# A gated-attention and feed-forward layer: the merge of the own products placed ahead of the scores on VectorE, the read of their diagonal behind both

## The chip, the cores and the metric

One core of one Trainium2 chip runs the whole program. The metric is device time in microseconds (us) of one execution, as the median of several runs. The engines are TensorE (PE, with its weight loads as PEld), VectorE (DVE), ScalarE (ACT), GpSimd (POOL) and SyncE (SP, here only the issuer of transfers).

## The reference, cut to what matters

The layer has a layer norm, a gated slot attention over 16 heads and 8 sequences of 256 tokens, and then a feed-forward part with packed 4-bit weights. The change lies in the attention, whose core is a recurrence over tokens for each head:

```
gt = exp(g_t); bw = b_t * w_t
Sk = Sk * gt[None, :] + k_t[:, None] * bw[None, :]
Sv = Sv * gt[:, None] + bw[:, None] * v_t[None, :]
a  = softmax((q_t @ Sk) * SCALE)
o_t = a @ Sv
```

The kernel computes it without the recurrence, as causal products of queries with keys inside blocks of 128 tokens, cut into seven levels of halves (1, 2, 4 ... 64 tokens) and one level between neighbouring blocks, each level with its own decay factors. The product of a token with itself, the diagonal, is a case of its own.

## The kernel before, in words

A *tile* is one head and 512 tokens (two sequences, four blocks of 128). There are 64 tiles, four for each of the 16 heads. All engines run the same software pipeline: in one *step* an engine does its share of up to four tiles at once, called `a` (the newest), `b`, `c` and `d` (the oldest), so each tile takes four steps to pass. The four steps of the first head are written out, the four steps of the other heads are the body of a loop (`run`, lines 372 to 382), and the order of the work within a step is written out by hand for each engine. Semaphores alone tie the engines together. SP's queue loads the weights of the next head; no transfer is issued by the lines that the change touches.

What happens around the change, for a tile T:

- PE forms the own products of keys and queries (four 128x128 blocks) into the PSUM bank `sbk` (line 1124). ACT scales them into `a_own` (lines 889 to 892, semaphore `own_read`). Blocks 2 and 3 of `a_own` belong to the same token pairs as blocks 0 and 1, mirrored, and DVE *merges* blocks 0 and 1 into the strictly lower triangle of blocks 2 and 3 with one predicated copy, whose mask is `below` (line 725, semaphore `merged`). DVE also reads the diagonal of all four blocks by four multiplications with the identity that sum along the row (line 720, tile `prods`, result `alpha`). In the code before, the diagonal is read first, the merge waits until it is read, and both stand at the very end of the step, where T is tile `a`.
- In the next step T is tile `b`. POOL waits for `merged` and then cuts the merged blocks into the seven levels with two large multiplications (line 505, called here the first and the second *cut*; `a_lev`). Behind them in POOL's order stand `r` (line 527), the weighting of the exponentials (line 514, `eP`) and the growth of the decay factors (lines 494 and 497). PE needs the levels for its score products (line 998).
- DVE collects the eight score products of tile `b` in `sT` (lines 588 to 603). PE turns `sT` into `sbk` (line 1028) once ACT has read the own products of tile `a` out of the same bank (`own_read`, line 1024). DVE then forms the scores (line 694, with `alpha`), their maximum (698) and its negative (700), for which ACT's exponentials wait (line 918). Next come `og` (706) and `den_eps` (709) of tile `c`; PE's sums of line 1051 need `den_eps`. Then follow diagonal and merge of tile `a`.
- The next step of DVE opens with two taps of the value convolution (line 581; the first needs ACT's scaled copy of line 780, which ACT makes behind its exponentials), then `ms` (lines 632 and 633), which waits for PE's sums of squares (line 1052), then a third tap, the four `prods` of the exponentials (line 642), `mix_own` (647), a memset (652), and the sums into the residual (661).

```python
for ch in range(NC):                                   # line 719
    last = dve.scalar_tensor_tensor(prods[:, ch, :], a_own[:, ch, :], 1.0, ident[:, :],
                                    ALU.mult, ALU.mult, accum_out=alpha[:, a.u % 2, ch:ch + 1])
last.then_inc(alpha_ready, 1)
```

Of the kernel before, what the change touches and what calls it, by code (L numbers as in the profile page):

```python
# [26 lines left out]
U32 = mybir.dt.uint32  # L27
# [4 lines left out]
P = 128  # L32
# [6 lines left out]
NS = TT // SEQ  # L39
# [10 lines left out]
def at_least(eng, sem, count):  # L50

    if not isinstance(count, int) or count > 0:
        eng.wait_ge(sem, count)
# [146 lines left out]
def attention(nc, sem, norm, args):  # L200
# [5 lines left out]
    with ctx:  # L206
        def sb(name, shape, dt=F32):
            return ctx.enter_context(nc.sbuf_tensor(name, shape, dt))

        def bank(name):  # L210
# [16 lines left out]
        below = sb("below", [P, P])  # L227
# [26 lines left out]
        a_own = sb("a_own", [P, NC, P])  # L254
# [38 lines left out]
        same_ready, masks_ready = sem("same_ready"), sem("masks_ready")  # L293
# [9 lines left out]
        merged, anti_zero = sem("merged"), sem("anti_zero")  # L303
        tok_full, tok_read, wss_ready, rho0_ready, rho1_ready, rho_ready = sem("tok_full"), sem("tok_read"), sem("wss_ready"), sem("rho0_ready"), sem("rho1_ready"), sem("rho_ready")
        vt_full, vt_read = sem("vt_full"), sem("vt_read")
        own_full, own_read = sem("own_full"), sem("own_read")
# [4 lines left out]
        alpha_ready, scores_ready, own_mix_ready, diag_done = (  # L311
            sem(n) for n in ("alpha_ready", "scores_ready", "own_mix_ready", "diag_done"))
# [3 lines left out]
        mix_full, mix_read, mix_seen = (sem(n) for n in ("mix_full", "mix_read", "mix_seen"))  # L316
# [4 lines left out]
        def walk(ap, offset, *dims):  # L321
            return bass.AP(tensor=ap.tensor, offset=ap.offset + offset,
                           ap=[list(ap.ap[0])] + [list(d) for d in dims])
# [60 lines left out]
        with nc.Block() as block:  # L384
# [176 lines left out]
            def _(dve):  # L561
# [4 lines left out]
                def step(dve, a, b, c, d):  # L566
                    def tap_back(a, n, back):

                        if a is None:
                            return  # L570
                        if back == 1:
                            at_least(dve, tap_done, a.times(4, n + 1))
                        else:
                            at_least(dve, conv_done, a.times(12, 3 * n + back - 1))
                        if n == W:
                            dst = walk(conv[:, n, :], back, (SEQ - back, NS), (1, SEQ - back))
                            src = walk(pj[n % 2][:, :], 0, (SEQ + back, NS), (1, SEQ - back))
                        else:
                            dst = walk(conv[:, n, :], 0, (SEQ + back, NS), (1, SEQ - back))
                            src = walk(pj[n % 2][:, :], back, (SEQ - back, NS), (1, SEQ - back))  # L580
                        dve.scalar_tensor_tensor(dst, src, taps[:, n, KW - 1 - back:KW - back], dst,  # L581
                                                 ALU.mult, ALU.add).then_inc(conv_done, 1)

                    def score(k):

                        at_least(dve, x_full, b.times(LV, k + 1))
                        if k == 0:
                            dve.tensor_tensor(picked(sT[:, :], 0), packed(xb[0][:, 0:SEQ], 0), right(b, 0), ALU.mult
                                              ).then_inc(x_read, 1)
                            return  # L590
                        if k >= 3:
                            at_least(dve, add_done, b.times(LV, k - 2))
                        dve.tensor_tensor(packed(part[:, k % 2, :], k), packed(xb[0][:, 0:SEQ], k), right(b, k), ALU.mult  # L593
                                          ).then_inc(x_read, 1)

                    def add(k):
                        at_least(dve, x_read, b.times(LV, k + 1))
                        if k == 1:
                            at_least(dve, zero_done, b.times(1, 1))
                        else:  # L600
                            at_least(dve, add_done, b.times(LV, k - 1))
                        dve.tensor_tensor(picked(sT[:, :], k), picked(sT[:, :], k), packed(part[:, k % 2, :], k), ALU.add  # L602
                                          ).then_inc(add_done, 2 if k == 7 else 1)

                    def mix(k):

                        at_least(dve, mix_full, c.times(LV, k + 1))
                        if k < 7:
                            if k == 0:
                                at_least(dve, diag_done, c.times(1, 1))  # L610
                            else:
                                at_least(dve, mix_read, c.times(LV, k))
                            dve.sem_inc(mix_seen, 1)
                            dve.copy_predicated(picked(mix_own[:, :, :].rearrange("p c q -> p (c q)"), k),  # L614
                                                mask_all(k).bitcast(U32), packed(xb[1][:, 0:SEQ], k)
                                                ).then_inc(mix_read, 1)
                        else:
                            dve.tensor_copy(mix_next[:, :, :].rearrange("p s t -> p (s t)"), xb[1][:, 0:SEQ]
                                            ).then_inc(mix_read, 1)
# [49 lines left out]
                    for k in range(LV):  # L669
                        if b is not None:  # L670
                            score(k)
                            if k >= 2:
                                add(k - 1)
                            if k == LV - 1:
                                add(k)
                        if c is not None:
                            mix(k)
                        if k == 3 and a is not None:
                            at_least(dve, wss_ready, a.times(1, 1))
                            at_least(dve, rho1_ready, a.times(1))  # L680
                            dve.tensor_scalar(rho0[:, :], wss[:, :], 1e-6, None, ALU.add).then_inc(rho0_ready, 1)
                        for n, back in taps_after.get(k, ()):
                            if back == 1 and a is not None and a.u == 0:
                                dve.wait_ge(taps_in[n], a.times(4, 16))
                            tap_back(a, n, back)
                        if k == 0 and norm_ahead(a):
                            norm.vector_scale(dve, a.u + 1)
                    if b is not None:

                        at_least(dve, s_full, b.times(1, 1))  # L690
                        at_least(dve, alpha_ready, b.times(1, 1))
                        at_least(dve, exp_done, b.times(1))
                        for ch in range(NC):
                            last = dve.scalar_tensor_tensor(scores[:, ch, :], w_tok[:, b.u % 2, ch, :], alpha[:, b.u % 2, ch:ch + 1],
                                                            sbk[:, ch * P:(ch + 1) * P], ALU.mult, ALU.add)
                        last.then_inc(scores_ready, 1)
                        at_least(dve, scores_ready, b.times(1, 1))
                        dve.tensor_reduce(top[:, :], scores[:, :, :], AX.X, ALU.max).then_inc(top_ready, 1)
                        at_least(dve, top_ready, b.times(1, 1))
                        dve.tensor_scalar(neg_top[:, :], top[:, :], -SCALE, None, ALU.mult).then_inc(negtop_ready, 1)  # L700
# [11 lines left out]
                    if a is not None:  # L712

                        at_least(dve, own_mix_ready, b.times(1) if b is not None else 0)
                        at_least(dve, scores_ready, a.times(1, -1))
                        if isinstance(a.g, int) and a.u == 0:
                            dve.wait_ge(masks_ready, 9)
                        at_least(dve, own_read, a.times(1, 1))
                        for ch in range(NC):
                            last = dve.scalar_tensor_tensor(prods[:, ch, :], a_own[:, ch, :], 1.0, ident[:, :],  # L720
                                                            ALU.mult, ALU.mult, accum_out=alpha[:, a.u % 2, ch:ch + 1])
                        last.then_inc(alpha_ready, 1)
                        at_least(dve, alpha_ready, a.times(1, 1))
                        dve.sem_inc(mix_seen, 1)
                        dve.copy_predicated(a_own[:, 2:4, :], walk(below[:, :], 0, (0, NS), (1, P)).bitcast(U32),  # L725
                                            a_own[:, 0:2, :]).then_inc(merged, 1)

                run(step)(dve)

# [717 lines left out]
```

## Time and profile before

| | us |
|---|---|
| median of 3 runs (lowest to highest) | 2526.16 (2525.09 to 2526.91) |
| the profiled execution | 2530.08 |
| its span, first to last instruction | 2528.4 |
| busy in the span: PE, DVE, ACT, POOL | 2159.9, 1839.7, 1654.3, 1448.8 |

The span is what the trace covers; 1.7 us of the execution lie around it. Busy time is summed over the whole program. The attention takes some 2100 us of the span, and the feed-forward part the rest. In lists of the trace, each row gives the start and the length of an instruction, its engine and line, what it writes and reads, and in brackets the idle time of the engine ahead of it with the instruction that ended it; "issue" there is time in which the engine waited for nothing that the trace shows.

### The profile page before, as it was taken

How to read it: one execution, taken by the hardware profiler on the slowest of the kernel's cores; microseconds unless marked ns; L12 is line 12 of the kernel's file. 1: busy time of each engine (PE TensorE's matmuls, PEld its weight loads, DVE VectorE, ACT ScalarE, POOL GpSimd, SP SyncE). 2: the span in 40 equal slices, each digit the busy share in tenths (PEclk: the TensorE clock that was granted, in tenths of full speed). 3: DMA queues.
4: the chain of work that ended last, by engine and by line, in shares of the span. 5: the costliest groups of instructions: out<-in, count | busy, mean ns of one | idle time of the engine just before them, and what ended most of it. 6: DMA issues, size and time to landing. Idle time of an engine off the chain costs nothing. (4 is left out here: it accounts for less than half of the span.)

```text
span 2528.4 us, 45486 instructions
## 1 busy us (share of the span) xinstructions
PE 2159.9 (85%) x11776; PEld 1593.3 (63%) x11776; DVE 1839.7 (73%) x4684; ACT 1654.3 (65%) x3953; POOL 1448.8 (57%) x1780
## 2 busy tenths in 40 slices
PE   6888888888888888888888888888888884889999
PEld 3666666666666666666666666666666663455555
DVE  4788888888888888888888888888888885641121
ACT  4777777777777777777777777777777762321111
POOL 4567676767666666666666676767666662110000
PEclk8999999999999999999999999999999995899999
DMA  1000000000000000000000000000000002000000
GB/s 51 4 8 8 8 6 8 5 9 5 9 4 10 4 11 4 11 4 11 4 11 4 11 4 11 4 11 4 11 4 11 4 1 53 1 9 1 8 9 9
DMA packets 50609, 22.42 MB, mean 9 GB/s; under 512 B 18656, under 2 KB 50144, under 8 KB 50400
## 3 DMA queue, kind: packets, MB, share of 16 engines
q1 hardware_dynamic: 50400, 20.55, 3.1%
q14 instruction: 190, 1.56, 0.2%
q8 instruction: 19, 0.31, 0.1%
HBM read 18.44 MB, written 2.10 MB: 8 GB/s over the span
## 5 line engine op out<-in xcount | busy, mean ns | idle before, releaser
L581 DVE SCALAR_TENSOR_TENSOR conv<-pj,taps,conv 128x510 f32<-128x510 f32 (+2 forms) x768 | 578.5, 753 | 65.1 <-issue 32.9
L494 POOL TENSOR_TENSOR scan<-halves,scan 128x256 f32<-128x256 f32 x448 | 324.8, 725 | 410.0 <-ACT halves L770 410.0
L998 PE MATMUL xb<-a_lev,lT 128*128 128x128 f32 x1792 | 298.1, 289 | 174.1 <-DVE part L593 99.8
L998 PEld LDWEIGHTS xb<-a_lev,lT 128*128 128x128 f32 x1792 | 240.9, 191 | 295.4 <-issue 215.3
L966 PE MATMUL pj<-normT,w_in 128*128 128x512 f32 x768 | 375.2, 612 | 42.5 <-DVE conv L581 42.5
L505 POOL TENSOR_TENSOR a_lev<-a_own,masks 128x768 f32<-128x768 f32 (+1 forms) x128 | 264.8, 2090 | 226.5 <-DVE a_own L725 226.5
L514 POOL TENSOR_TENSOR eP<-eT,halves 128x256 f32<-128x256 f32 x448 | 348.0, 783 | 0.2 <-ACT eT L820 0.2
L1017 PE MATMUL xb<-eP,halves 128*128 128x128 f32 x1792 | 295.3, 288 | 38.2 <-POOL eP L514 22.4
L614 DVE COPY_PREDICATED mix_own<-masks,xb 128x256 f32<-128x256 uint32 x448 | 270.8, 604 | 57.3 <-PE xb L1017 57.1
L497 POOL TENSOR_TENSOR scan<-halves 128x256 f32<-128x256 f32 x448 | 310.6, 693 | 0.0
L770 ACT ACTIVATE halves<-scan 128x512 f32<-128x512 f32 x448 | 299.3, 668 | 0.0
L780 ACT ACTIVATE conv<-pj,taps 128x512 f32<-128x512 f32 x256 | 175.0, 684 | 175.7 <-PE pj L966 89.1
L1017 PEld LDWEIGHTS xb<-eP,halves 128*128 128x128 f32 x1792 | 236.9, 192 | 73.0 <-issue 33.0
L966 PEld LDWEIGHTS pj<-normT,w_in 128*128 128x128 f32 x768 | 133.2, 193 | 151.9 <-issue 100.5
L1306 DVE TENSOR_TENSOR inter<-gelu,ffn 128x512 f32<-128x512 f32 x64 | 43.9, 687 | 250.2 <-PE ffn L1389 213.4
L593 DVE TENSOR_TENSOR part<-xb,halves 128x256 f32<-128x256 f32 x384 | 160.5, 418 | 82.5 <-PE xb L998 82.5
L800 ACT ACTIVATE lT<-lb 128x256 f32<-128x256 f32 x512 | 193.8, 378 | 39.5 <-PE lb L982 34.9
L602 DVE TENSOR_TENSOR sT<-sT,part 128x256 f32<-128x256 f32 x448 | 203.8, 455 | 8.7
L1351 ACT ACTIVATE gelu<-ffn 128x512 f32<-128x512 f32 x64 | 38.1, 595 | 241.2 <-PE ffn L1379 241.1
L982 PE MATMUL lb<-ident,halves 128*128 128x128 f32 x896 | 172.3, 274 | 1.4 <-DVE ms L633 1.0
L755 ACT ACT_TABLE_LOAD x128 | 164.2, 1283 | 2.2
L890 ACT ACTIVATE a_own<-sbk,rho 128x128 f32<-128x128 f32 x256 | 73.2, 368 | 102.7 <-PE sbk L1124 101.5
(159 smaller groups left out, 4567.0 us busy)
## 6 DMA issues: line engine op xcount, KB each, us to landing
w_in<-in_L_attn_Ww SPq DMA_DIRECT2D x16, 128.0 KB, 2.2
w_in<-in_L_attn_Wk SPq DMA_DIRECT2D x16, 128.0 KB, 2.2
w_in<-in_L_attn_Wq SPq DMA_DIRECT2D x16, 128.0 KB, 2.3
w_in<-in_L_attn_Wv SPq DMA_DIRECT2D x16, 128.0 KB, 2.3
wo_raw<-in_L_attn_Wo SPq DMA_DIRECT2D x16, 128.0 KB, 2.0
out<-resid SPq DMA_DIRECT2D x4, 512.0 KB, 3.0
resid<-in_L_attn_hidden_states SPq DMA_DIRECT2D x1, 1536.0 KB, 8.2
wf<-in_L_attn_Wf SPq DMA_DIRECT2D x16, 64.0 KB, 1.9
```

The source lines that it names most:

```text
L494: pool.tensor_tensor(walk(line, 0, (2 * h, P // h), (TT + h, 2), (1, h)), packed(half(i, k)[:, 0:SEQ], k), walk(line, h, (2 * h, P // h), ...
L497: pool.tensor_tensor(walk(line, SEQ, (2 * h, P // h), (TT + h, 2), (1, h)), packed(half(i, k)[:, SEQ:TT], k), walk(half(i, k), 2 * h - 1, ...
L505: pool.tensor_tensor(walk(a_lev[:, low], 0, (NS * P, n), (1, NS * P)), walk(a_own[:, 2], 0, (0, n), (1, NS * P)), walk(masks[:, low, 0], 0 ...
L514: pool.tensor_tensor(packed(eP[:, k, :], k), picked(eT[:, :], k), right(c, k), ALU.mult).then_inc(ep_done, 1)
L581: dve.scalar_tensor_tensor(dst, src, taps[:, n, KW - 1 - back:KW - back], dst, ALU.mult, ALU.add).then_inc(conv_done, 1)
L602: dve.tensor_tensor(picked(sT[:, :], k), picked(sT[:, :], k), packed(part[:, k % 2, :], k), ALU.add).then_inc(add_done, 2 if k == 7 else 1)
L614: dve.copy_predicated(picked(mix_own[:, :, :].rearrange("p c q -> p (c q)"), k), mask_all(k).bitcast(U32), packed(xb[1][:, 0:SEQ], k)).the ...
L770: act.activation(packed(half(i, k), k), moved(i, k), ACT.Copy).then_inc(keep_done, 2 if k == 6 else 1)
L800: act.activation(lT[:, k % 3].rearrange("p c m -> p (c m)"), lb[:, 0:NS * P], ACT.Copy).then_inc(lev_read, 1)
L966: last = pe.matmul(pj[n % 2][:, :], w_in[:, n, k, :], normT[:, k, cols(a.u, TT)], start=(k == 0), stop=(k == KT - 1))
L998: last = pe.matmul(xb[0][:, cols(n)], lT[:, k % 3, n, :], a_lev[:, k, n, :], start=True, stop=True)
L1017: last = pe.matmul(xb[1][:, cols(n)], left(c, k, n if k < 7 else 1 - n), eP[:, k, cols(n)], start=True, stop=True)
```

## The change

The merge moves from behind the diagonal, at the end of DVE's step, to a place between the collecting of the score products and the scores. The diagonal stays at the end and now waits for the merge. The merge no longer waits for the diagonal. It writes only below the diagonal, so the values read are the same. No other engine's code is changed.

```diff
+                    if a is not None:
+                        if isinstance(a.g, int) and a.u == 0:
+                            dve.wait_ge(masks_ready, 9)
+                        at_least(dve, own_read, a.times(1, 1))
+                        dve.sem_inc(mix_seen, 1)
+                        dve.copy_predicated(a_own[:, 2:4, :], walk(below[:, :], 0, (0, NS), (1, P)).bitcast(U32),
+                                            a_own[:, 0:2, :]).then_inc(merged, 1)
                     if b is not None:
                         at_least(dve, s_full, b.times(1, 1))
...
                         at_least(dve, scores_ready, a.times(1, -1))
-                        if isinstance(a.g, int) and a.u == 0:
-                            dve.wait_ge(masks_ready, 9)
-                        at_least(dve, own_read, a.times(1, 1))
+                        at_least(dve, merged, a.times(1, 1))
                         for ch in range(NC):
                             last = dve.scalar_tensor_tensor(prods[:, ch, :], a_own[:, ch, :], 1.0, ident[:, :],
                                                             ALU.mult, ALU.mult, accum_out=alpha[:, a.u % 2, ch:ch + 1])
                         last.then_inc(alpha_ready, 1)
-                        at_least(dve, alpha_ready, a.times(1, 1))
-                        dve.sem_inc(mix_seen, 1)
-                        dve.copy_predicated(a_own[:, 2:4, :], walk(below[:, :], 0, (0, NS), (1, P)).bitcast(U32),
-                                            a_own[:, 0:2, :]).then_inc(merged, 1)
```

## Rows read from the trace of the kernel before

**Rows 1.** Waits, whole span: who waited for whom, us in total, times, longest.

```profile
POOL a_lev L505 <- DVE a_own L725: 226.5, 62, 4.6
DVE scores L694 <- PE sbk L1028: 28.0, 64, 0.8
...
DVE ms L632 <- PE lb L1052: 29.5, 47, 0.7
```

**Rows 2.** Timeline of DVE, one ordinary step: start, us, engine, line, operation, idle.

```profile
1007.39 0.42 DVE L618 COPY mix_next<-xb 128x256 f32<-128x256 f32 x1
1008.23 1.12 DVE L694 SCALAR_TENSOR_TENSOR scores<-w_tok,alpha,sbk 128x128 f32<-128x128 f32 x4 [0.42 <-PE sbk L1028]
...
1010.11 0.17 DVE L700 TENSOR_SCALAR neg_top<-top 128x4 f32<-128x4 f32 x1
...
1010.89 0.15 DVE L709 SCALAR_TENSOR_TENSOR den_eps<-den 128x4 f32<-128x4 f32 x1
1010.96 0.29 DVE L720 SCALAR_TENSOR_TENSOR prods<-a_own,ident 128x128 f32<-128x128 f32 x1
...
1011.81 0.08 DVE L720 DVE_READ_ACCUMULATOR prods<-a_own,ident 128x1 f32 x1
1012.04 0.45 DVE L725 COPY_PREDICATED a_own<-below,a_own 128x256 f32<-128x256 uint32 x1 [0.15 <-DVE prods L720]
1012.57 1.53 DVE L581 SCALAR_TENSOR_TENSOR conv<-pj,taps,conv 128x510 f32<-128x510 f32 x2
1014.72 0.16 DVE L632 SCALAR_TENSOR_TENSOR ms<-lb,den_eps 128x2 f32<-128x2 f32 x1 [0.62 <-PE lb L1052]
```

**Rows 3.** The same timeline of DVE further on, behind ms.

```profile
1015.54 1.41 DVE L642 SCALAR_TENSOR_TENSOR prods<-e,w_tok 128x128 f32<-128x128 f32 x1
...
1017.51 0.07 DVE L642 DVE_READ_ACCUMULATOR prods<-e,w_tok 128x1 f32 x1
...
1018.62 0.42 DVE L661 SCALAR_TENSOR_TENSOR resid<-xb,r,resid 128x256 f32<-128x256 f32 x1
```

**Rows 4.** Timeline of POOL, the same ordinary step.

```profile
1007.58 0.72 POOL L494 TENSOR_TENSOR scan<-halves,scan 128x256 f32<-128x256 f32 x1 [1.74 <-ACT halves L770]
1008.26 0.72 POOL L497 TENSOR_TENSOR scan<-halves 128x256 f32<-128x256 f32 x1
1012.65 4.14 POOL L505 TENSOR_TENSOR a_lev<-a_own,masks 128x768 f32<-128x768 f32 x2 [3.66 <-DVE a_own L725]
```

**Rows 5.** Timeline of ACT, the same step: its copy behind the exponentials.

```profile
1011.87 0.67 ACT L780 ACTIVATE conv<-pj,taps 128x512 f32<-128x512 f32 x1
```

**Rows 6.** Timeline of PE, the same step: its sums take den_eps.

```profile
1013.23 0.28 PE L1051 MATMUL lb<-den_eps,anti 128*128 128x1 f32 x2
```

**Rows 7.** Timeline of DVE in the first steps, a cut on POOL beside it.

```profile
86.72 2.42 DVE L642 SCALAR_TENSOR_TENSOR prods<-e,w_tok 128x128 f32<-128x128 f32 x1
```

**Rows 8.** Timeline of POOL in the first steps.

```profile
84.83 4.15 POOL L505 TENSOR_TENSOR a_lev<-a_own,masks 128x768 f32<-128x768 f32 x2
```

**Rows 9.** Timeline of DVE at an edge of the loop over heads.

```profile
1043.41 0.45 DVE L725 COPY_PREDICATED a_own<-below,a_own 128x256 f32<-128x256 uint32 x1 [0.15 <-DVE prods L720]
1046.54 1.53 DVE L581 SCALAR_TENSOR_TENSOR conv<-pj,taps,conv 128x510 f32<-128x510 f32 x2 [2.68 <-issue]
1047.98 0.15 DVE L632 SCALAR_TENSOR_TENSOR ms<-lb,den_eps 128x2 f32<-128x2 f32 x1
...
1049.40 0.88 DVE L642 SCALAR_TENSOR_TENSOR prods<-e,w_tok 128x128 f32<-128x128 f32 x1
...
1051.68 0.42 DVE L661 SCALAR_TENSOR_TENSOR resid<-xb,r,resid 128x256 f32<-128x256 f32 x1
```

**Rows 10.** Timeline of POOL at the same edge.

```profile
1044.04 4.12 POOL L505 TENSOR_TENSOR a_lev<-a_own,masks 128x768 f32<-128x768 f32 x2 [3.69 <-DVE a_own L725]
...
1049.35 0.79 POOL L514 TENSOR_TENSOR eP<-eT,halves 128x256 f32<-128x256 f32 x1
```

**Rows 11.** Source view of line 136, a tensor_scalar over four columns: least, median, longest ns.

```profile
L136 DVE TENSOR_SCALAR var_eps<-moments x8: 170/170/584, 6.3 to 2421.6; 128x4 f32<-128x4 f32 x8
```

## The prediction on record

> **What bounds the kernel now.** I read the list of waits first, then the timeline of each engine through one ordinary step of the attention and through one edge of the loop over heads. The list shows the wait at which the change aims: POOL's first cut sits idle for the merge 62 times, 226.5 us in total, or 3.65 us a step [rows 1]. Idle time counts only where its end decides something, so the timelines come next. In the ordinary step POOL has finished line 497 at 1008.98, and its two cuts run from 1012.65 to 1016.79 [rows 4]. What needs the cuts does not press: PE's first level product goes into a bank that DVE's residual sums still read, and these come at 1018.62 [rows 3], 1.8 us behind the cuts.
>
> DVE is the engine that sets the step. Behind `sT` it copies (until 1007.81), waits 0.42 us for PE's turned scores (64 times, 28.0 us in all), and then runs almost without a pause through scores, maximum, `og`, `den_eps`, diagonal and merge [rows 1, 2]. The convolution taps follow directly at 1012.57, and then DVE waits 0.62 us for PE's sums of squares before `ms` at 1014.72 [rows 2]. That wait occurs 47 times [rows 1]: the ordinary steps. From `ms` on, DVE runs again to the residual sums at 1018.62 [rows 3], and every later wait of its step is for PE work that DVE's own convolution taps released. So the length of a step is set by two stretches: up to `ms`, where PE has the last word by 0.62 us, and behind `ms`, where DVE has it.
>
> One row in the second stretch matters most. The first of the four products of line 642 takes 1.41 us and ends at 1016.95, 0.16 us behind POOL's second cut [rows 3, 4]. The same instruction form takes 0.29 us for the diagonal, while POOL is idle [rows 2]. In the first steps one of them takes 2.42 us, beginning at 86.72 in the middle of the two cuts and ending at 89.14, 0.16 us behind their end at 88.98 [rows 7, 8]. A product with both operands in SBUF that meets a cut is held until that cut ends; one that gets through between the two cuts leaves the next one held for the whole second cut.
>
> **The change part by part.** *The merge ahead of the scores* falls into the 0.42 us that DVE waits anyway. PE may turn the scores only after `own_read`, so the new wait for `own_read` cannot end later than the wait for the turned scores behind it; scores, maximum and the exponentials queue behind it and lose nothing by it. The merge asks for its turn at 1007.81, while line 494 runs on POOL until 1008.30 [rows 2, 4]. It reads `below` and `a_own`, both in SBUF, as the products of line 642 do; no row shows a merge with POOL busy. Not held, it ends at 1008.26 (0.45 us); held as line 642 is, at 1008.62 (0.16 us behind POOL, and 0.16 us for twice the columns, as 0.45 to 0.29 in [rows 2]). I take held, since the operands are of the same kind. The scores then start up to 0.4 us late. `neg_top` (0.17 us) may also be held by the first cut; its nearest row, another four-column tensor_scalar, ranges from 0.17 to 0.58 us [rows 11]. ACT's copy for the first tap, which stands behind the exponentials and ends at 1012.54 [rows 5], is then up to 0.8 us later, at 1013.3. That is hidden, because DVE does not come to the tap before 1014.2, as follows.
>
> *POOL's cuts* start when merge and line 497 are done: at 1008.98, or, if the merge pushes line 497 back, near 1009.25. Their 4.14 us then end between 1013.12 and 1013.4; I take 1013.35.
>
> *`den_eps` and the diagonal* came at 1010.89 to 1011.89 with POOL idle [rows 2]. Now they fall into the cuts. At the latest the second cut holds them until 1013.35; a product that slips through between the cuts saves nothing, as [rows 7] show. Behind the hold the rest of line 642 is done 0.79 us after the cut (1017.58 against 1016.79) [rows 3, 4]; with 0.07 us for `den_eps` the diagonal ends at 1014.2. The taps begin there in place of 1012.57. From the first tap to `ms` it is 1.44 us where nothing else waits [rows 9], so `ms` starts at 1015.65 in place of 1014.72: 0.93 us late, and the 0.62 us of waiting for PE are gone. PE's sums take `den_eps` at 1013.23 now [rows 6]; getting it near 1013.5 moves them by 0.3 us, to 1015.0, still ahead of that.
>
> *Behind `ms`* something is given back. Line 642 no longer meets the second cut. It does not run free either: `r` follows `ms`, and behind it line 514 holds the last product. That pattern exists already, at the edges, where the cuts end before line 642 comes: one product takes 0.88 us beside line 514 [rows 9, 10]. From `ms` to the residual sums it is 3.70 us there (1051.68 less 1047.98) against 3.90 us in the ordinary step (1018.62 less 1014.72) [rows 2, 3, 9]. So 0.20 us come back, and an ordinary step grows by 0.73 us; 47 of them by 34 us. Bounds: with the merge not held and `den_eps` not waiting, `ms` is 0.63 us late and the step grows by 0.43 us (20 us); with every hold, 0.1 us more for `neg_top` between the cuts, the taps at their slower 1.53 us, and nothing given back, by 1.1 us (53 us).
>
> *The edges.* Sixteen heads leave 14 jumps back in the loop. Behind the merge at an edge DVE stands 2.68 us for nothing that the trace shows before the first tap at 1046.54 [rows 9]. The cuts there would end at 1044.72 (31.37 us behind the ordinary step's, as the two merges are) [rows 2, 9] and the diagonal at 1045.58. If the 2.68 us begin only then, the tap comes at 1048.26, 1.7 us later than now. If they pass while the diagonal is held, since nothing in front of the jump waits for a result of DVE any longer, the tap can come 1.0 us earlier. No row decides; I take 0, between -13 and +24 us for all 14.
>
> *Removed*: the merge's wait for the diagonal, 0.15 us a step, and its place behind it, 0.45 us. In the ordinary step they only moved DVE toward a wait that had 0.62 us to spare, so they are worth nothing there. No transfer moves and no queue of SP is passed. The wait for `masks_ready` moves for the first tile alone.
>
> The sum is +34 us. The profiled execution took 2530.08 us (span 2528.4), 3.9 us above the median of 2526.16; the sum adds to either, so I forecast 2560 us.
>
> A page weighs on this. The Trainium skill, "SBUF — State Buffer", section "Who interferes with whom", says that a VectorE instruction with two SBUF inputs and a GpSimd instruction that reads SBUF shut each other out for the whole instruction, the later one waiting. By that rule the diagonal waits for the cuts and the time is 2560; without it, it is the 2508 of the first rival. The 1.41 and 2.42 us of line 642 agree [rows 3, 7].
>
> **The rivals.** *Faster: the diagonal is not held.* If it runs beside the cuts, or is done before they start, `ms` stays with PE at 1014.72, the 0.20 us behind it come back in 47 steps (9 us), and the tail of DVE's iteration is 0.6 us shorter at 14 edges (8 us): 2508 us. For it: no row shows the diagonal itself beside a cut. Against it: line 642 has the same form and is held in each step. It decides at 1011.9: only cuts that begin later find the diagonal done, and POOL is free at 1009. Chance 0.13.
>
> *No change.* The held diagonal costs nothing if the cuts end by 1012.4 (1014.72 less 1.44 and 0.86), or if later waits of DVE take up the delay: about 2526 us. Against it: 4.14 us of cuts from 1009 end past 1013, and the later waits hang on DVE's own taps. Chance 0.07.
>
> *Much slower: the edges pay in full*, 1.7 us at each of 14, with 34 us: 2584 us. For it: the stall of 2.68 us now follows directly on the last instruction. Against it: that instruction waits for a result, and the new last ones do not. Chance 0.15.
>
> That the merge does not come earlier can be ruled out, as its only wait is over before the scores can start.
>
> **How the numbers follow.** The forecast has 0.65. Its own range is 2533 to 2595: 20 to 53 us from the steps and -13 to +24 from the edges, not all ends at once. The costly-edge case lies within it, and the other two, together 0.20, are left out. About 0.2%, or 5 us, is what a measurement of this kernel can tell from no change: faster 0.13, same 0.07, slower 0.80.
>
> **What would show it.** In the changed trace POOL's wait for the merge is gone, and the cuts begin some 1.2 us after the merge is asked for. The first product of the diagonal, or `den_eps`, takes about 2 us and ends 0.1 to 0.2 us behind the second cut. DVE no longer waits for PE before `ms`. Line 642 shows no 1.41 us in ordinary steps, but one of about 0.9. An ordinary step lasts 32.1 us in place of 31.37. I am wrong if the diagonal keeps 0.29 us each beside a cut, if `ms` still waits for PE, or if the step grows while the diagonal is not what grew.

## The result and the profile after

The changed kernel is slower: median 2549.94 us (2546.32 to 2552.94, 4 runs) against 2525.62 us (2523.85 to 2526.91, 4 runs); the ratio is 1.0096, with a 95% interval of 1.0079 to 1.0114. The forecast was 2560 us within 2533 to 2595. The profiled execution took 2546.32 us (span 2544.6), the fastest of the four.

The wait at which the change aims is gone. In the list of waits, POOL's cuts no longer appear as waiting for the merge, which [rows 1] put at 226.5 us. POOL now waits for `ms` instead, and DVE waits for PE's turned scores twice in place of 64 times:

```profile
POOL r L527 <- DVE ms L633: 201.6, 64, 17.0
...
DVE conv L581 <- ACT conv L782: 24.2, 15, 11.1
...
DVE scores L702 <- PE sbk L1030: 0.8, 2, 0.4
```

In that list PE's sums no longer stand as what `ms` waits for (47 times before). One ordinary step of the changed kernel, in the timeline of DVE (start, us, line, operation; the merge is now line 694, the scores 702, `neg_top` 708, `og` 714, `den_eps` 717, the diagonal 726):

```profile
983.96 0.42 DVE L618 COPY mix_next<-xb 128x256 f32<-128x256 f32 x1
984.29 0.87 DVE L694 COPY_PREDICATED a_own<-below,a_own 128x256 f32<-128x256 uint32 x1
985.06 1.11 DVE L702 SCALAR_TENSOR_TENSOR scores<-w_tok,alpha,sbk 128x128 f32<-128x128 f32 x4
...
986.93 0.60 DVE L708 TENSOR_SCALAR neg_top<-top 128x4 f32<-128x4 f32 x1
...
988.04 1.79 DVE L717 SCALAR_TENSOR_TENSOR den_eps<-den 128x4 f32<-128x4 f32 x1
989.76 0.28 DVE L726 SCALAR_TENSOR_TENSOR prods<-a_own,ident 128x128 f32<-128x128 f32 x1
...
990.61 1.52 DVE L581 SCALAR_TENSOR_TENSOR conv<-pj,taps,conv 128x510 f32<-128x510 f32 x2
992.05 0.15 DVE L632 SCALAR_TENSOR_TENSOR ms<-lb,den_eps 128x2 f32<-128x2 f32 x1
...
993.46 0.88 DVE L642 SCALAR_TENSOR_TENSOR prods<-e,w_tok 128x128 f32<-128x128 f32 x1
...
995.74 0.81 DVE L661 SCALAR_TENSOR_TENSOR resid<-xb,r,resid 128x256 f32<-128x256 f32 x2
```

And POOL beside it:

```profile
984.13 0.72 POOL L494 TENSOR_TENSOR scan<-halves,scan 128x256 f32<-128x256 f32 x1 [1.76 <-ACT halves L772]
984.82 0.91 POOL L497 TENSOR_TENSOR scan<-halves 128x256 f32<-128x256 f32 x1
985.69 4.13 POOL L505 TENSOR_TENSOR a_lev<-a_own,masks 128x768 f32<-128x768 f32 x2
```

The rows of DVE and of POOL are read against each other. The merge (0.87 us, 0.45 in [rows 2]) stands behind line 494, and line 497 stands behind the merge (0.91 us in place of 0.72). `neg_top` (0.60 in place of 0.17) stands behind the first cut. `den_eps`, an operation on four columns that took 0.15 us, now takes 1.79 and ends at 989.83, as the second cut does (989.82). The diagonal behind it is not held itself, it is only late. There is no idle time ahead of `ms`, where [rows 2] have 0.62 us for PE. Taken from the start of line 618, `ms` comes at 8.09 us, against 7.33 in [rows 2], and the residual sums at 11.78 against 11.23.

From the starts of line 618 over the whole attention, 45 comparable ordinary steps last 31.91 us in the mean, against 31.33 before, and the 14 edges 32.96 against 33.11. Together that is 24 us, what the medians differ by.

### The profile page after: what moved, and what is told of

The parts are those of the page before. It is cut to its first block and busy times, and to the rows that moved or that the text cites. A ratio compares the mean times of both kernels' runs of the same rounds, so it can differ in the third digit from the quotient of the medians.

```text
span 2544.6 us, 45485 instructions
## 1 busy us (share of the span) xinstructions
PE 2171.3 (85%) x11776; PEld 1583.8 (62%) x11776; DVE 1960.8 (77%) x4684; ACT 1652.5 (65%) x3953; POOL 1463.0 (57%) x1780
## 5 line engine op out<-in xcount | busy, mean ns | idle before, releaser
L497 POOL TENSOR_TENSOR scan<-halves 128x256 f32<-128x256 f32 x448 | 343.0, 766 | 0.0
L514 POOL TENSOR_TENSOR eP<-eT,halves 128x256 f32<-128x256 f32 x448 | 329.3, 741 | 0.0
L527 POOL TENSOR_TENSOR r<-ms,minus_half 128x4 f32<-128x4 f32 x64 | 64.5, 1008 | 201.6 <-DVE ms L633 201.6
```

Source lines behind the costliest of these rows:

```text
L497: pool.tensor_tensor(walk(line, SEQ, (2 * h, P // h), (TT + h, 2), (1, h)), packed(half(i, k)[:, SEQ:TT], k), walk(half(i, k), 2 * h - 1, ...
L514: pool.tensor_tensor(packed(eP[:, k, :], k), picked(eT[:, :], k), right(c, k), ALU.mult).then_inc(ep_done, 1)
```

## The experiments

All kernels are compared with the kernel before on the same chip, and all but the last compute the whole layer. A step is counted from one start of line 618 to the next.

**The cuts wait for the diagonal.** The changed kernel with one more wait on POOL.

```diff
                         at_least(pool, merged, b.times(1, 1))
+                        at_least(pool, alpha_ready, b.times(1, 1))
```

> The changed kernel with one more wait: POOL begins its cuts only when the diagonal has been read. The merge stays ahead of the scores. Theory (the cost is DVE's den_eps and diagonal held by the cuts): nothing of DVE's tail is held any more, ms goes back to PE's time, 7.3 us behind the start of the copy of line 618 in place of 8.1, and the cuts end about 0.35 us earlier than in the kernel before, so line 642 is held less than 1.41 us; an ordinary step lasts about 31.0 us against 31.9 in the changed kernel and 31.34 before; about 2501 us. Rival (the merge in front of the scores makes them and the exponentials late, and that is the cost): the place of the merge is unchanged, so the time stays near 2550 us.

Measured: 2504.91 us, ratio 0.9915 (0.9899 to 0.9932): faster than either kernel. DVE in an ordinary step (one line number up from here):

```profile
806.75 0.42 DVE L619 COPY mix_next<-xb 128x256 f32<-128x256 f32 x1
807.09 0.88 DVE L695 COPY_PREDICATED a_own<-below,a_own 128x256 f32<-128x256 uint32 x1
...
809.73 0.17 DVE L709 TENSOR_SCALAR neg_top<-top 128x4 f32<-128x4 f32 x1
...
810.45 0.15 DVE L718 SCALAR_TENSOR_TENSOR den_eps<-den 128x4 f32<-128x4 f32 x1
...
814.08 0.16 DVE L633 SCALAR_TENSOR_TENSOR ms<-lb,den_eps 128x2 f32<-128x2 f32 x1 [0.35 <-PE lb L1055]
...
814.89 0.98 DVE L643 SCALAR_TENSOR_TENSOR prods<-e,w_tok 128x128 f32<-128x128 f32 x1
```

The merge stands where the change put it and is still held, and the scores are as late as in the changed kernel. Yet `neg_top` and `den_eps` are short again, `ms` waits for PE again, and it comes 7.33 us behind line 619. So the loss was neither in the merge's new place nor in the late scores. It was in the cuts that ran beside DVE's tail.

**`den_eps` ahead of the merge.** The changed kernel with the four lines of `den_eps` moved.

```diff
+                        dve.scalar_tensor_tensor(den_eps[:, :], den[:, c.u % 2, :], 1e-5, den[:, c.u % 2, :],
+                                                 ALU.mult, ALU.mult).then_inc(den_ready, 1)
...
                         dve.copy_predicated(a_own[:, 2:4, :], walk(below[:, :], 0, (0, NS), (1, P)).bitcast(U32),
...
-                        dve.scalar_tensor_tensor(den_eps[:, :], den[:, c.u % 2, :], 1e-5, den[:, c.u % 2, :],
-                                                 ALU.mult, ALU.mult).then_inc(den_ready, 1)
```

> The changed kernel with den_eps moved ahead of the merge, so that it no longer meets the second cut. Theory (whatever product with two SBUF operands comes next is held until the second cut ends): the first product of the diagonal now takes about 1.8 us in place of den_eps, ms moves by 0.1 us at most, and the time stays at 2550 us, 5 us either way. Rival (the cost is that den_eps comes late for PE's sums of squares, for which ms waits): den_eps is ready 5 us earlier, ms goes back toward 7.3 us behind the copy of line 618, and the time falls to about 2526 us.

Measured: 2550.24 us, ratio 1.0100 (1.0083 to 1.0117), the time of the changed kernel. DVE in an ordinary step:

```profile
824.88 0.59 DVE L692 SCALAR_TENSOR_TENSOR den_eps<-den 128x4 f32<-128x4 f32 x1
825.39 0.43 DVE L700 COPY_PREDICATED a_own<-below,a_own 128x256 f32<-128x256 uint32 x1
...
828.71 1.93 DVE L728 SCALAR_TENSOR_TENSOR prods<-a_own,ident 128x128 f32<-128x128 f32 x1
```

The hold passes to whatever comes next: `den_eps` takes line 494 in place of the merge, which is free at 0.43 us, and the first product of the diagonal takes the second cut. That `den_eps` came late for PE cost nothing.

**The cuts later.** The changed kernel with the cuts waiting for `neg_top`.

```diff
                         at_least(pool, merged, b.times(1, 1))
+                        at_least(pool, negtop_ready, b.times(1))
```

> The changed kernel with one more wait: POOL begins its cuts only when neg_top of the same DVE step is done. neg_top is then not held, and the cuts begin about 1.55 us later than in the changed kernel, so their end, until which the diagonal is held, is 1.55 us later too. Theory (the end of the second cut sets ms): an ordinary step grows by about 1.5 us, 47 of them by 70 us, and the 14 edges by some 0.6 us each; about 2630 us. Rival (the cost is neg_top held by the first cut, which makes the exponentials late): that hold is gone, and the time falls to 2526 us or below.

Measured: 2624.27 us, ratio 1.0397 (1.0379 to 1.0414). DVE, and then POOL, in an ordinary step:

```profile
884.83 0.17 DVE L709 TENSOR_SCALAR neg_top<-top 128x4 f32<-128x4 f32 x1
...
885.54 1.50 DVE L718 SCALAR_TENSOR_TENSOR den_eps<-den 128x4 f32<-128x4 f32 x1
886.97 0.28 DVE L727 SCALAR_TENSOR_TENSOR prods<-a_own,ident 128x128 f32<-128x128 f32 x1
...
887.18 2.43 DVE L727 SCALAR_TENSOR_TENSOR prods<-a_own,ident 128x128 f32<-128x128 f32 x1
```

```profile
885.22 4.24 POOL L505 TENSOR_TENSOR a_lev<-a_own,masks 128x768 f32<-128x768 f32 x2 [1.59 <-DVE neg_top L709]
```

`neg_top` is free and the time is far worse, so the hold of `neg_top` was not the cost. The cuts begin 1.6 us later and the ordinary step grows by 1.4 to 1.5 us, to 33.3 to 33.4. The diagonal shows both halves of the mechanism: `den_eps` is held by the first cut, the first product slips through between the cuts, and the second is held to the end of the second cut (889.61 against 889.46), as in [rows 7].

**A wait at the end of the step.** The changed kernel with the wait for its own diagonal that the merge used to bring.

```diff
                         last.then_inc(alpha_ready, 1)
+                        at_least(dve, alpha_ready, a.times(1, 1))
```

> The changed kernel with a wait of DVE for its own diagonal as the last thing of its step, as the kernel before had one in front of the merge. Theory for the edges (the stall of 2.7 us at the jump back now passes while the diagonal is held, because nothing near the jump waits for a DVE result): the jump waits for the diagonal again, the first tap at an edge comes about 2.2 us later, 14 of them cost 31 us, and the ordinary steps some 0.1 us each, 5 us; about 2585 us. Rival (the stall is shorter in the changed kernel for another reason, not by that wait): only the 5 us of the ordinary steps, about 2555 us.

Measured: 2594.63 us, ratio 1.0278 (1.0261 to 1.0295). Ordinary steps last 32.13 us, 0.2 more than in the changed kernel, and the edges 35.0 to 35.9, some 2.5 more; the theory had the direction, and its 2585 us were 10 too low. First the edge of the changed kernel, with ACT's copy for the tap, each in its timeline; then DVE at an edge with the wait:

```profile
1055.38 1.53 DVE L581 SCALAR_TENSOR_TENSOR conv<-pj,taps,conv 128x510 f32<-128x510 f32 x2 [0.90 <-ACT conv L782]
```

```profile
1054.66 0.69 ACT L782 ACTIVATE conv<-pj,taps 128x512 f32<-128x512 f32 x1 [1.66 <-issue]
```

```profile
812.04 1.53 DVE L581 SCALAR_TENSOR_TENSOR conv<-pj,taps,conv 128x510 f32<-128x510 f32 x2 [3.11 <-ACT conv L784]
```

In the changed kernel the tap starts 0.03 us behind ACT's copy. With the wait it is 3.11 us of idle time, and here the name behind the arrow misleads: ACT's copy was done at 809.81, 2.2 us earlier. What DVE waits for is the jump, which the wait in front of it holds back. The trace has the jump itself, as the branch of DVE's sequencer (DVEq) at line 377 and its first instruction behind it:

```profile
L377 DVEq COMPARE_BRANCH  x1: 63/63/63, 809.0 to 809.0; - x1
L377 DVEq FUSED_REGOPS  x1: 74/74/74, 811.9 to 811.9; - x1
```

With the wait the branch comes 0.1 us behind the end of the diagonal, and the next instruction 2.8 us behind the branch. In the changed kernel, at the edge shown, the branch came at 1051.8, before `den_eps` began, and the next instruction at 1055.1, so most of the stall passed while `den_eps` and the diagonal still ran. ACT has such a branch of its own there, at 1051.4, and goes on at 1054.5. The Trainium skill, "Runtime: NRT & Kernel Launch", section "Instruction fetch mechanics", says that a taken branch to a target outside the current window stalls until its instructions are fetched. The 2.8 us behind the branch agree with a stall there; no run here shows the fetch as its cause.

**The diagonal ahead of `og`, and the same without the move.** The first kernel is that with the cuts waiting for the diagonal, with `den_eps` and diagonal ahead of `og` (its edit on top of that wait is shown); the second is the kernel before, with `den_eps`, diagonal and merge ahead of `og` and no other edit.

```diff
-                        dve.tensor_tensor(og[:, :], ob[:, :], gate[:, :], ALU.mult).then_inc(og_done, 1)
...
                         dve.scalar_tensor_tensor(den_eps[:, :], den[:, c.u % 2, :], 1e-5, den[:, c.u % 2, :],
                                                  ALU.mult, ALU.mult).then_inc(den_ready, 1)
...
                         last.then_inc(alpha_ready, 1)
...
+                        dve.tensor_tensor(og[:, :], ob[:, :], gate[:, :], ALU.mult).then_inc(og_done, 1)
```

> The changed kernel with POOL's cuts waiting for the diagonal, and in DVE's tail den_eps and the diagonal ahead of og, so that the diagonal is read 0.69 us earlier. Theory (a cut may begin once no product with two SBUF inputs is left in DVE's tail, and the earlier it ends, the less line 642 is held behind ms): the cuts begin 4.1 to 4.2 us behind the copy of line 618, 0.7 us earlier than with the wait for the diagonal alone (4.8), and end near 8.4; the first product of line 642 takes about 0.4 us in place of 1.0, and an ordinary step falls from 31.06 to about 30.5 us; about 2479 us. Rival (behind line 642 mix_own then meets POOL's line 514 and is held as at the edges): the gain shrinks to about 0.2 us a step, about 2495 us.

> The kernel before, without the move, but with den_eps, diagonal and merge ahead of og: the merge still waits for the diagonal, and so the cuts cannot begin before the diagonal is read. Theory (the gain comes from when the cuts end, not from where the merge stands): the cuts begin 0.7 us earlier than before, 4.6 us behind the copy of line 618, line 642 is held 0.7 us less, and with og as last work of the step the jump at the edges no longer waits for the diagonal; an ordinary step falls from 31.34 to about 30.7 us; about 2487 us. Rival (the early merge is what made the kernel with the wait for the diagonal fast): near 2520 us.

Measured: 2503.15 us, ratio 0.9901 (0.9885 to 0.9917), with the move, and 2508.63 us, ratio 0.9926 (0.9913 to 0.9940), without it. The cuts begin 4.33 and 4.61 us behind the copy, close to what was expected, and the first product of line 642 takes 0.5 and 0.8 us. But the ordinary step is 31.05 us in the first kernel and 31.05 in two of three in the second (31.17 behind an edge), hardly less than with the wait for the diagonal alone (31.07 in the mean). Both expectations of time were too low, and the rival of the first was wrong too: its `mix_own` takes the undisturbed 0.69 us. The rival of the second falls by its step: without the early merge an ordinary step is about as short as with it, so what made the kernel with the wait fast was when the cuts run, not where the merge stands. What stops the step shows further on in DVE's timeline of the first kernel:

```profile
815.92 0.49 DVE L643 SCALAR_TENSOR_TENSOR prods<-e,w_tok 128x128 f32<-128x128 f32 x1
...
817.09 0.69 DVE L648 TENSOR_TENSOR mix_own<-ident,own_mix 128x512 f32<-128x512 f32 x1
...
820.51 0.63 DVE L589 TENSOR_TENSOR sT<-xb,halves 128x256 f32<-128x256 f32 x1 [0.17 <-PE xb L1003]
821.32 1.28 DVE L615 COPY_PREDICATED mix_own<-masks,xb 128x256 f32<-128x256 uint32 x1 [0.18 <-PE xb L1022]
```

The two waits of 0.17 and 0.18 us are for PE's first products of the step. They suggested PE as the next bound, and the last kernel tried that.

**Less work on PE.** The kernel with the diagonal ahead of `og`, with a quarter of the gate product; it leaves out three quarters of the gate's second projection.

```diff
-                        pe.matmul(fb[:, :], wg2[:, :], g1T[:, cols(c.u, TT)], start=True, stop=True).then_inc(gate_full, 1)
+                        pe.matmul(fb[:, 0:P], wg2[:, :], g1T[:, c.u * TT:c.u * TT + P], start=True, stop=True).then_inc(gate_full, 1)
```

> The kernel with the diagonal ahead of og and the cuts waiting for it, but PE's gate product covers only 128 of its 512 columns, which leaves out three quarters of the gate's second projection; PE has some 0.65 us less to do ahead of the first score product of each step. Theory (in that kernel the residual sums came 0.5 us earlier than with the wait for the diagonal alone, yet the step stayed at 31.05 us, because PE's own run of products up to the first score product now ends last): DVE's waits of 0.17 and 0.18 us for PE behind the residual sums go, and an ordinary step falls by 0.2 to 0.4 us to about 30.75; about 2490 us. Rival (ACT or POOL, not PE, sets the 31.05 us): the step stays at 31.05 us, about 2503 us.

Measured: 2495.32 us, ratio 0.9879 (0.9860 to 0.9898). Two of the three ordinary steps of a head last 30.50 us, 0.55 less, more than expected. PE's stretch from the turned scores to the first score product, first in the kernel with the whole gate product and then with a quarter:

```profile
807.92 0.65 PE L1033 MATMUL sbk<-ident,sT 128*128 128x128 f32 x4 [0.52 <-DVE sT L603]
...
819.87 0.61 PE L1003 MATMUL xb<-a_lev,lT 128*128 128x128 f32 x4
```

```profile
835.37 0.66 PE L1033 MATMUL sbk<-ident,sT 128*128 128x128 f32 x4 [0.52 <-DVE sT L603]
...
846.67 0.63 PE L1003 MATMUL xb<-a_lev,lT 128*128 128x128 f32 x4
```

Between these rows neither list shows idle time of PE, and the stretch falls from 11.95 to 11.30 us. So the bound at 31.05 us was PE's run of products from the turned scores to the first products of lines 1003 and 1022, for which DVE had waited. The ordinary step that follows an edge took 31.07 to 32.3 us, and its cause stays open.

## Why the prediction was right, and where a term was off

- *The merge ahead of the scores costs the step nothing.* Right. It was held as assumed, and the kernel with the cuts waiting for the diagonal, where it stands in the same place and is held the same, is the faster one.
- *The cuts come earlier and hold `den_eps` or the diagonal until the second cut ends.* Right. It was `den_eps`, and with `den_eps` out of the way the diagonal. All that the earlier cuts gave is the shorter hold behind `ms`, below; the collision is the loss, shown by taking it away (2504.91 us), by passing it on to another instruction (2550.24) and by making it longer (2624.27).
- *PE's 0.62 us ahead of `ms` are used up and DVE sets `ms`.* Right, but the term was too large: `ms` is 0.76 us late, not 0.93. The cuts ended 5.86 us behind the start of line 618, where 5.96 had been worked out, and from there to `ms` it took 2.23 us in place of 2.30.
- *0.20 us come back behind `ms`.* Right in kind: from `ms` to the residual sums it is 3.69 us, the pattern of the edges, with one product of 0.88 us. The size was read from one step, in which line 642 was held longer than in most: over the 45 ordinary steps of the kernel before the stretch is 3.83 us in the mean, not 3.90, so 0.14 us came back.
- *An ordinary step grows by 0.73 us.* Mis-sized: 0.58 us (31.33 to 31.91). The delay of 0.76 less the 0.14 makes 0.62, and the rest of the step took up 0.04. So 47 steps make 27 us, not 34.
- *The edges cost nothing, between -13 and +24 us.* They gave 0.15 us each, 2 us. The stall passes beside the held tail, as one of the two bounds had it, and the wait at the end brought it back. What ends last is ACT's copy, which comes behind ACT's own jump; I had not seen that. That the 0 taken between the bounds came near is luck.

The forecast of 34 us was 10 too high, 7 of it from the ordinary step and 2 from the edges. The faster rival falls since `den_eps` took 1.79 us beside the cut. The rival of no change falls since the cuts ended 5.86 us behind the start of line 618, later than the 5.01 that it needed (1012.4), and since the later waits took up only 0.04 us. The costly-edge rival falls since the edges grew shorter. Of the signs of being wrong, the last holds by its letter, as the diagonal is not what grew; it was `den_eps`, which the same paragraph names beside it, and the kernel with `den_eps` ahead of the merge shows that the diagonal is held as well.

## What to carry to other kernels

An idle wait on one engine is worth removing only if its end decides something, and if the work that moves up has room where it lands. Here the end of POOL's 3.65 us a step decided how long line 642 is held. With the cuts behind the diagonal they ended 0.27 us earlier than in the kernel before (9.05 us behind the copy against 9.32, in the mean), and the ordinary step was 0.26 us shorter. Ending the wait 3.5 us early put 4 us of SBUF work on POOL beside instructions of DVE that were held by it. Before work on POOL is started earlier, list what DVE does in its new place and how many of those instructions read two operands from SBUF. Starting the same work just behind the last of them was worth 0.7 to 1.0% over the kernel before, in three kernels. Moving DVE's PSUM work (`og`, not held beside a cut: 0.68 us) to that place let the cuts start earlier still, though PE by then set the step.

## What was not expected of the hardware

The prediction had left both of the following open. Size does not protect: `den_eps`, four columns wide, was held 1.79 us. An operation with one tensor operand was held too: `neg_top`, 0.60 us in place of 0.17. The Trainium skill, "SBUF — State Buffer", section "Who interferes with whom", names copy, cast and tensor_scalar, which can run in a two-port mode, beside the instructions with two SBUF inputs. The 0.60 us agree, though no run here shows in which mode `neg_top` ran. The hold works both ways: POOL's line 497 took 0.91 us in place of 0.72 behind the held merge.
